# Moving the expert feed-forward of a routed layer into the heads of the attention that precedes it, in 256-token units

**Profile.** How to read it: one execution, slowest core, us unless ns; L and a number is a source line. 1 busy time by engine, 2 the same in 40 slices (tenths; PEclk the granted TensorE clock), 3 DMA queues, 4 the chain that set the end, 5 groups by cost and what they waited for, 6 DMA issues and landing times.

```text
span 2460.3 us, 40000 instructions
## 1 busy us (share of the span) xinstructions
PE 2309.3 (94%) x15188; PEld 900.0 (37%) x15192; DVE 431.1 (18%) x774; ACT 2190.2 (89%) x2513; POOL 207.7 (8%) x211
## 2 busy tenths in 40 slices
PE   7889999999999999999999999999999989999997
PEld 3522222222222222222222222222222228888886
DVE  6210100000000000000000000000000006666666
ACT  4499999999999999999999999999999996666653
POOL 1000402020101101000000000000000000000056
PEclk9999999999999999999999999999999999999999
DMA  6631111101010101010000000010001105444334
GB/s 232 242 139 27 60 31 39 42 25 43 25 42 30 43 25 51 25 27 19 23 20 21 20 21 20 20 27 15 27 14 28 48 9 165 148 165 149 120 100 123
DMA packets 92677, 150.55 MB, mean 61 GB/s; under 512 B 15176, under 2 KB 61152, under 8 KB 92512
## 3 DMA queue, kind: packets, MB, share of 16 engines
q1 hardware_dynamic: 83056, 119.39, 15.7%
q0 software_dynamic: 9456, 28.85, 3.4%
HBM read 94.19 MB, written 54.00 MB: 60 GB/s over the span
## 4 chain that ended last, share of the span: by engine, by line
ACT 48%; issue 26%; PE 21%; POOL 3%; DVE 1%; ACTq 1%; DMA 0%; POOLq 0%; DVEq 0%; SPq 0%
ACT probs L813 47%; PE PS L690 8%; PE PS L705 4%; PE PS L522 2%; PE PS L614 2%; PE PS L626 2%; PE PS L559 1%; POOL got_sb L967 1%; POOL slot_in L967 1%; POOL y_sb L967 1%; PE PS L680 1%; PE PS L637 1%; ACTq L812 1%; PE PS L514 0%; PE PS L532 0%
## 5 line engine op out<-in xcount | busy, mean ns | idle before, releaser
L813 ACT ACTIVATE probs<-PS 128x1024 f32<-128x1024 f32 x2048 | 1882.2, 1198 | 20.9 <-PE PS L614 18.3
L626 PE MATMUL PS<-probs,v_head 128*32 128x512 f32 x8192 | 1094.7, 606 | 0.3 <-ACT probs L813 0.3
L614 PE MATMUL PS<-q_ring,k_stack 50*128 50x512 f32 x4096 | 752.2, 445 | 116.4 <-ACT probs L813 9.3
L614 PEld LDWEIGHTS PS<-q_ring,k_stack 50*128 50x128 f32 x4096 | 307.7, 185 | 1023.0 <-ACT probs L813 1009.1
L626 PEld LDWEIGHTS PS<-probs,v_head 128*32 128x32 f32 x8192 | 161.3, 108 | 373.3 <-issue 372.0
L1161 DVE COPY o_sb<-PS 128x512 f32<-128x512 f32 x32 | 22.1, 692 | 1037.0 <-PE PS L626 1037.0
L690 PE MATMUL PS<-x_hi,w_hi 128*128 128x512 f32 x372 | 149.2, 401 | 0.2 <-DVE prod L1239 0.2
L690 PE MATMUL PS<-x_hi,w_lo 128*128 128x512 f32 x372 | 146.6, 394 | 0.0
L690 PE MATMUL PS<-x_lo,w_hi 128*128 128x512 f32 x372 | 146.6, 394 | 0.0
L931 POOL DMA_DIRECT2D slot_in<-slot_x x23 | 17.3, 753 | 1284.5 <-PE PS L614 1034.8
L862 ACT ACTIVATE hid_hi<-hid 128x512 fp32r<-128x512 f32 (+1 forms) x93 | 58.8, 632 | 69.0 <-PE PS L705 67.0
(11 more groups left out here) (130 smaller groups left out, 1101.2 us busy)
## 6 DMA issues: line engine op xcount, KB each, us to landing
w_raw<-in_w SPq DMA_DIRECT2D x48, 352.0 KB
k_stack<-qk_parts SPq DMA_DIRECT2D x120, 128.0 KB
q_ring<-qk_parts SPq DMA_DIRECT2D x188, 64.0 KB
slot_x<-spare SPq DMA_DIRECT2D x23, 512.0 KB, 5.6
slot_in<-slot_x POOLq DMA_DIRECT2D x23, 512.0 KB, 5.5
slot_y<-y_sb SPq DMA_DIRECT2D x23, 512.0 KB, 2.8
k_stack<-qk_parts SPq DMA_DIRECT2D x136, 64.0 KB
qk_parts<-v_all SPq DMA_DIRECT2D x8, 1024.0 KB, 6.3
```

The source lines that it names most:

```text
L614: last = pe.matmul(bank(2 * score_buffer(turn, g) + r), k_stack[rows, kt * P:(kt + 1) * P], q_ring[rows, sweep, i * CH:(i + 1) * CH], star ...
L626: last = pe.matmul(bank(6 + sweep)[VW * j:VW * (j + 1), :], v_head[:, kt, :], probs[:, slot, (j % 2) * CH:(j % 2 + 1) * CH], start=(kt == ...
L813: nc.scalar.activation(probs[:, prob_slot(g), :], bank(2 * score_buffer(turn, g), 2), ACT.Exp, scale=ENERGY_SCALE).then_inc(s_exp, 1)
```

**Starting point.**

| what | value |
| --- | --- |
| time of the kernel, median of 3 | 2464.97 us |
| the profiled execution: its own time, and its span | 2462.0 us, 2460.3 us |
| PE (TensorE matmul) busy | 2309.3 us, 94% |
| ACT (ScalarE) busy | 2190.2 us, 89% |
| DVE (VectorE) busy | 431.1 us, 18% |
| POOL (GpSimd) busy | 207.7 us, 8% |
| from 1000 to 1100 us (attention): PE, ACT, DVE busy | 94.76, 99.83, 4.42 us |
| from 2100 to 2200 us (experts): PE, ACT, DVE busy | 100.00, 63.68, 67.01 us |
| granted TensorE clock, mean | 0.992 |

**Reference program.**

```python
xn = layernorm(x)                                     # [1, 4096, 256]
# attention, 16 heads of 16
energy = einsum('bqhd,bkhd->bhqk', q, k)
attn   = softmax(energy / sqrt(256), axis=-1)
a      = einsum('bhqk,bkhd->bqhd', attn, v)
# feed-forward: 8 experts, the best 2 of each token, and a shared one
scores = softmax(xn @ gate_w.T); idx = top_k(scores + gate_b, 2)
expert = lambda x, w1, b1, w3, b3, w2, b2: silu((x @ w1 + b1) * (x @ w3 + b3)) @ w2 + b2   # 256 -> 352 -> 256
y = sum over the two experts of scores * expert(xn);  z = shared expert(xn)
out = x + a + y + z
```

**Patch.** The expert stage is cut into units of 256 tokens: 16 of the shared expert (SH) and 39 of the routed experts (ST), 55 in all. Each head from 1 to 14 holds up to four units of 16 steps. On odd steps TensorE issues the scores and then one of eight slots of a unit (six of 6 matmuls, two of 9, each 256 columns wide); on even steps it issues the scores and then the value matmuls of two key tiles. The transposes that turn a unit's tokens and an attention output stand in even steps. All feed-forward results share one PSUM bank, and the attention outputs another. The waits on the exponentials are now one for each group of scores. Silu becomes a tanh of ScalarE with the rest on VectorE; the copies that split operands move from ScalarE to VectorE. ScalarE keeps the exponentials and one tanh of 768 columns for each unit. Shared units come first, while their tokens are scattered into the slots; the routed rows are gathered and added beside the last head. The loops are written out.

```diff
-CH = 512
+QC = 512
+CH = 256
...
+SH = T // CH
+UNITS = SH + ST
+PER_HEAD = 4
+UNIT_STEPS = GS // PER_HEAD
...
+            def turn_tokens(u):
...
+                for dt in range(DT):
+                    for t in range(TPU):
+                        last = pe.transpose(bank(F_BANK)[:, (dt * TPU + t) * P:(dt * TPU + t + 1) * P],
+                                            slot_in[:, u % 2, t, dt * P:(dt + 1) * P], ident_sb[:, :])
+                last.then_inc(s_T, 1)
+
+            def up(u, j, w):
+
+                n = 0
+                for dt in range(DT):
+                    for a, b in ((w13_hi, x_hi), (w13_hi, x_lo), (w13_lo, x_hi)):
+                        last = pe.matmul(f_half(w)[0:FT[j], :], a[u % 2][:, w, dt, j * P:j * P + FT[j]],
+                                         b[:, dt * CH:(dt + 1) * CH], start=(n == 0), stop=(n == 3 * DT - 1))
+                        n += 1
+                last.then_inc(s_ab, 1)
+
+            def down(u, t):
+
+                n = 0
+                for j in range(3):
+                    rows = FT[j] + (j == 2)
+                    for a, b in ((hid_hi, w2_hi), (hid_hi, w2_lo), (hid_lo, w2_hi)):
+                        last = pe.matmul(f_half(t), a[0:rows, j, t * P:(t + 1) * P], b[0:rows, j, :], start=(n == 0), stop=(n == 8))
+                        n += 1
...
+            def ffn_slot(u, i):
+
+                if i == 0 and u < UNITS:
+                    pe.wait_ge(s_w13, u + 1)
+                    pe.wait_ge(s_xboth, u + 1)
+                    up(u, 0, 0)
+                if i == 1 and u < UNITS:
+                    pe.wait_ge(s_gin, 3 * u + 1)
+                    up(u, 0, 1)
...
+                if i == 4 and u > 0:
...
+                    pe.wait_ge(s_hlo, u)
+                    down(u - 1, 0)
+                if i == 5 and u > 0:
+                    down(u - 1, 1)
+                if i == 6 and u < UNITS:
...
+                        pe.wait_ge(s_yc, u)
+                    up(u, 2, 0)
...
+            def step_scores(h, k, last=False):
+
+                for g in (2 * k + 1, 2 * k + 2):
+                    pe.wait_ge(s_exp, h * GH + g - 2)
+                    if g < GH:
+                        scores(h, h, g)
+                    elif not last:
+                        scores(h + 1, h + 1, g - GH)
...
+            def mixed_head(h):
+
+                for k in range(1, GS + 1):
+                    u = (h - 1) * PER_HEAD + (k - 1) // UNIT_STEPS
+                    i = (k - 1) % UNIT_STEPS
+                    step_scores(h, k)
+                    if k % 2:
+                        ffn_slot(u, i // 2)
+                        continue
+                    if i == 7 and u % 2 == 0:
+                        pe.wait_ge(s_prod, 3 * u + 2)
+                        turn_output(h * 2 - 1 + (u // 2) % 2)
+                    if i == UNIT_STEPS - 1 and u + 1 < UNITS:
+                        pe.wait_ge(s_prod, 3 * u + 3)
+                        turn_tokens(u + 1)
+                    for kt in (k - 2, k - 1):
+                        values(h, kt // NT, kt % NT)
...
+            plain_head(0, first=True)
+            for h in range(1, H - 1):
+                mixed_head(h)
+            plain_head(H - 1, last=True)
...
+            def tanh(u):
+
+                act.wait_ge(s_prod, 3 * u + 3)
+                if u:
+                    act.wait_ge(s_hlo, u)
+                nc.scalar.activation(hid[:, :, :], prod[u % 2][:, :, :], ACT.Tanh).then_inc(s_tanh, 1)
```

More of the change, by code:

```diff
@@ new lines, in layer_program @@
+        with ExitStack() as fallback:
+            q_every = fallback.enter_context(nc.sbuf_tensor("q_every", [P, T], f32r))
+        probs = sb("probs", [P, NPB, 2 * QC], f32)
+        v_all = sb("v_all", [P, NT, VE], f32)
+        v_head = sb("v_head", [P, NT, VW], f32)
+        o_sb = sb("o_sb", [P, QC], f32)
+        with ExitStack() as stage:
+            early = stage.enter_context(nc.sbuf_tensor("early", [P, DT * T], f32))
+            part_a = stage.enter_context(nc.sbuf_tensor("part_a", [P, NP_ * NJ * QC], f32r))
@@ L160, in layer_program @@
+        got = [early[:, b * TPC * TOP * D:(b + 1) * TPC * TOP * D].rearrange("p (t k n) -> p t k n", t=TPC, k=TOP) for b in range(GB)]
         pflat = probs[:, :, :].rearrange("p a b -> p (a b)")
@@ L296, in stored, with f_half @@
             return (c // 2 + 1) * (16 * NP_)
-        def up_bank(w, half, j):
-            return bank(2 * w + (half + j) % 2)
+        F_BANK = 6
+        O_BANK = 7
+        def f_half(w):
+            return PS[:, F_BANK * QC + w * CH:F_BANK * QC + (w + 1) * CH]
         block = ctx.enter_context(nc.Block())
@@ new lines, in next_queries, with next_keys @@
+            def next_queries(h, sweep):
+                sp.wait_ge(s_scores, h * GH + (sweep + 1) * GS + sweep * SETTLE)
+                load_q_rows(h + 1, sweep)
+                load_q_shift(h + 1, sweep)
+            def next_keys(h, i):
+                sp.wait_ge(s_scores, h * GH + GS + 2 * KTB * (i + 1) + (SETTLE if i == KB - 1 else 0))
+                load_k_rows(h + 1, i)
+            load_up(0)
+            next_queries(0, 0)
+            for i in range(3):
+                next_keys(0, i)
@@ new lines, in _ @@
+            for h in range(1, H - 1):
+                for q in range(PER_HEAD):
+                    u = (h - 1) * PER_HEAD + q
+                    if u + 1 < UNITS:
+                        load_up(u + 1)
+                    if u < UNITS:
+                        load_down(u)
+                    if q == 0:
+                        next_keys(h - 1, 3)
+                        next_queries(h - 1, 1)
+                    if q == 1:
+                        next_queries(h, 0)
+                    if q == 2:
+                        next_keys(h, 0)
+                    if q == 3:
+                        next_keys(h, 1)
+                        next_keys(h, 2)
@@ L590, in _ @@
                             for n in range(4):
-                                col = (4 * half + n) * CH
-                                last = pe.matmul(bank(4 * half + n), q_every[0:ROWS, t * P:(t + 1) * P], k_stack[0:ROWS, col:col + CH],
+                                col = (4 * half + n) * QC
+                                last = pe.matmul(bank(4 * half + n), q_every[0:ROWS, t * P:(t + 1) * P], k_stack[0:ROWS, col:col + QC],
                                                  start=True, stop=True)
@@ L614, in scores, with values @@
                     last = pe.matmul(bank(2 * score_buffer(turn, g) + r), k_stack[rows, kt * P:(kt + 1) * P],
-                                     q_ring[rows, sweep, i * CH:(i + 1) * CH], start=True, stop=True)
+                                     q_ring[rows, sweep, i * QC:(i + 1) * QC], start=True, stop=True)
                 last.then_inc(s_scores, 1)
-            def values(h, sweep, kt, first):
-                if kt == 0 and not first:
-                    pe.wait_ge(s_norm, h * 2 + (sweep - 1))
+            def values(h, sweep, kt):
+                n = h * 2 + sweep
+                if kt == 0 and n:
+                    pe.wait_ge(s_osb, n)
                 if sweep == 0 and kt % KTB == 0:
@@ L625, in values @@
                     slot = prob_slot(sweep * GS + 2 * kt + j // 2)
-                    last = pe.matmul(bank(6 + sweep)[VW * j:VW * (j + 1), :], v_head[:, kt, :],
-                                     probs[:, slot, (j % 2) * CH:(j % 2 + 1) * CH], start=(kt == 0), stop=(kt == NT - 1))
+                    last = pe.matmul(bank(O_BANK)[VW * j:VW * (j + 1), :], v_head[:, kt, :],
+                                     probs[:, slot, (j % 2) * QC:(j % 2 + 1) * QC], start=(kt == 0), stop=(kt == NT - 1))
                 if kt == NT - 1:
@@ L631, in values, with turn_output @@
                     last.then_inc(s_pvb, 1)
-            def reduce(sweep, n):
+            def turn_output(n):
                 pe.wait_ge(s_osb, n + 1)
                 for t in range(TPC):
-                    last = pe.transpose(bank(6 + sweep)[:, t * P:(t + 1) * P], o_sb[:, t * P:(t + 1) * P], ident_sb[:, :])
+                    last = pe.transpose(bank(F_BANK)[:, t * P:(t + 1) * P], o_sb[:, t * P:(t + 1) * P], ident_sb[:, :])
                 last.then_inc(s_red, 1)
-            def head(h, turn, first=False, last=False):
-                for k in range(1, GS + 1):
-                    pe.wait_ge(s_exp, h * GH + 2 * k)
-                    for g in (2 * k + 1, 2 * k + 2):
-                        if g < GH:
-                            scores(h, turn, g)
-                        elif not last:
-                            scores(h + 1, turn + 1, g - GH)
-                    values(h, (k - 1) // NT, (k - 1) % NT, first)
-                    if k == 4 and not first:
-                        reduce(1, h * 2 - 1)
-                    if k == NT + 4:
-                        reduce(0, h * 2)
-                    if first and k == GS - 4:
+            def turn_tokens(u):
+                if u < SH:
```

(244 more changed lines are left out.)

559 lines of the change are left out of this document (175 added, 384 removed).

**Estimate beforehand.** TensorE was taken as the bound in heads 1 to 14: start 141, heads 0 and 15 at 117.6 each, 55 x 33.5 = 1843, empty unit 29.4, tail 12, together 2260 us; predicted 2245, 8 times in 10 between 2150 and 2310.

**Outcome.** Change in run time: -6.7%.

The kernel after takes 2300.47 us, the median of eight runs between 2298.35 and 2301.98 us, beside 2464.34 us for the kernel before: a ratio of 0.9333 with a 95% interval of 0.9323 to 0.9344, 164 us less.

The account below looks back on a forecast made before the run.

Parts of the forecast that it names:

- That TensorE, and not ScalarE, would set the pace: In heads 1 to 14, TensorE was to need 33.5 us a unit, ScalarE 30.1 us, so TensorE becomes the bound.
- The price of a matmul: In the expert slots, a matmul of 256 columns was estimated to start every 0.12 us, against 0.23 with 512 columns.
- The saving by two key tiles at once: In attention's even steps, values for two key tiles together should save a changeover, an estimated 0.14 us per pair of steps.
- The unit: TensorE's sum for 16 steps with scores, paired values, expert matmuls, transposes and changeovers: 33.5 us, 55 times in heads 1 to 14.
- the changeover into and out of a slot: TensorE's switch between attention matmuls and a slot's expert matmuls, counted as 0.8 us in a unit.
- The start: Time counted besides the exponentials before the expert stage: 2022.6 us less 1881 of exponentials, 141 us.
- The written sum of 2260 us: Whole kernel: start, heads 0 and 15, 55 units, one empty unit and tail added to 2260 us.
- The last step: Lowered 2260 to 2245 us: scores and slots may pass without changeover (44 us less), VectorE's order may cost short waits.
- The case for a slower kernel: The TensorE and VectorE chain through one shared bank stalls each unit about 4 us more, near 2480 us; slower 0.03.
- 2075 us for a kernel in which ScalarE is the bound again: Whole kernel: were ScalarE still the bound, 2075 us would be reached.

**Why the prediction was right, and which terms were off.**

**The main cause.** The change hides the experts in the heads of attention, but TensorE had little room there, so it became the bound. A unit of 16 steps takes 34.43 us (55 units from 243.85 to 2137.44 us) where ScalarE's exponentials alone took 29.4: 5.0 us more, 277 us in all. From end to end, what follows the last exponential shrinks from 437.7 us to 12.1 (2285.5 to 2297.6). The stretch from the first exponential to the last grows by 267 us, from 1896.0 (126.56 to 2022.59) to 2162.9 (122.67 to 2285.5): the 277, less 14 us of waits that ScalarE had there before, and some 4 us more outside the units. With a first exponential 3.9 us earlier this makes 163 us, the difference of the two spans; the times differ by 164. That the matmuls in the slots set the pace was shown by adding one matmul to each three: 990 more in all made the kernel 111.8 us slower (2412.3 us), 113 ns each. ScalarE's new work was not the main cause: with the tanh cut to four columns the kernel still took 2292.9 us, 7.6 us less.

**That TensorE, and not ScalarE, would set the pace was right.** The prediction read this from one step of the kernel before in which TensorE lagged behind a transpose: 1.65 us of work in a step of 1.84, so about 3 us free in 16 steps, for some 6.5 us of expert matmuls and 0.85 of transposes. After the change, TensorE's groups in the middle of attention have no idle time before them, and ScalarE waits 40.1 us of 400 before its exponentials.

**The price of a matmul was right.** It was taken as half of the 0.23 us between starts of 512-column matmuls, 0.12 us; in the slots the starts are 0.12 us apart (1208.13, 1208.25), and the added matmuls cost 113 ns each. The Trainium skill, "TensorE: Matmul & The Clock Gate", section "Back-to-back issue gap", gives N / 2.4 + 2.5 ns for an isolated matmul, 109 ns for 256 columns. The 113 ns nearly agree, though these matmuls stand in a stream. The same section of the Trainium skill says that a sustained stream has 131 ns for 512 columns. The 0.23 us of the kernel before disagree, and for its matmuls the measurement decides.

**The saving by two key tiles at once was right.** It was estimated at 0.14 us a pair of steps. With one tile in each step a pair lasted 4.22 instead of 4.09 us, and the kernel took 2347.1 us, 47 us more.

**The unit was undersized by 0.9 us.** The sum said 33.5 us, the run 34.43, which over 55 units is 51 us. Most of it, 0.7 us in eight slots, is the changeover into and out of a slot, put at 0.1 us and in fact 0.2: the first matmul of a slot is followed after 0.23 us by the second instead of 0.12, and the last is followed by the scores after 0.21. An odd step of scores and six expert matmuls took 1.57 us, where the sum has 1.48. The rest is 0.12 us of waiting after each tanh, and 0.96 instead of 0.85 us for transposes.

**The start was oversized by 15 us, which was luck.** Subtracting all exponentials from the begin of the expert stage gave 141 us, so head 1 at 258.6; head 1 began at 243.85. The first exponential of the kernel before stands at 126.56 us: the sum had counted the 14 us in which ScalarE waits between exponentials as part of the start. This hid part of the miss. The written sum of 2260 us becomes 2296 with the unit at 34.43 and head 1 at its true start; with the start of the sum it would have been 2311, above the 2310 of the range.

**The last step went the wrong way.** From 2260 the prediction moved down to 2245 because scores and slots might pass into each other without a changeover. The trace shows one on both sides of every slot, and the time was 2300, inside the range but near its upper end.

**The case for a slower kernel did not come about.** It needed each unit to stall 4 us in the chain of TensorE and VectorE through the one bank. The trace shows no idle time of TensorE before the slots, and the first matmul of a slot starts 0.66 us after the scores before it (1207.24 to 1207.90, 1224.36 to 1225.02), the same 0.66 after which the values start in an even step (1208.81 to 1209.47).

**A bound that the prediction did not see lies 100 us below.** It gave 2075 us for a kernel in which ScalarE is the bound again. With one of three products left out of each expert matmul the kernel took 2218.5 us, with two left out it stopped at 2200.7, and with one key tile of values in each step besides, it fell to 2122.9. So the long even step, which holds the values of two key tiles, is a gain of 47 us while TensorE is full and a loss of 78 us when it is not: after the exponential that frees a score buffer, a group of scores and 1.85 us of values pass before the next scores begin, and ScalarE starts on those only 0.55 us later. The three buffers, 2.75 us of exponentials, do not quite last, and a gap of about 0.26 us opens in each pair. That the long step is the floor is shown by the last of these runs; the part of the buffers is worked out from the times, as no run changed their number.

**What to carry to other kernels.**

Before a stage is hidden under another engine's bound, find a place in the profile where the host engine lags and catches up, and read the time between starts there: its busy share (95% here, with 10% of each step truly free) does not say how much room is left. Then count each change of the kind of matmul as a cost of its own, on both sides of every inserted piece. Merging work into fewer, longer blocks saves those changeovers, but a block must stay shorter than what the buffers give the other engine to do, or it becomes the next bound.

**What the runs showed of the hardware that was not expected.**

A slot costs about 0.1 us on each side beyond its own matmuls, where the trace shows no wait. Going in it is the second matmul that comes late (0.23 us after the first, 0.12 us between the others); going out the scores come 0.21 us after the last matmul of the slot. With weights of 96 columns in place of 128 the second matmul comes 0.19 us after the first (1233.91, 1234.10), so the weights have a part in it; whether the change of the kind of matmul or the loading of the first weights takes the time is not shown. Two blocks of values in place of one block of twice the length cost 0.13 us (4.22 against 4.09 us a pair).

A tanh between exponentials costs only its own time: it starts at 1208.70 and the next exponential at 1209.44, as the timeline of ScalarE in the kernel after shows, with nothing between them:

```profile
1207.78 1.03 ACT L816 ACTIVATE probs<-PS 128x1024 f32<-128x1024 f32 x1 [0.93 <-PE PS L592]
1208.70 0.83 ACT L807 ACTIVATE hid<-prod 128x768 f32<-128x768 f32 x1
1209.44 2.85 ACT L816 ACTIVATE probs<-PS 128x1024 f32<-128x1024 f32 x3
```

The Trainium skill, "ScalarE: Activation LUTs", section "Table sets: the hidden batching unit", lists exp and tanh in one set, so that going from one to the other needs no second load. The trace agrees, with 0.74 us from the tanh's start to the next exponential and no load between them.
